# Second attention: the value product in eight groups of two heads, and key chunks of 128 instead of 125

**Profiler page.** One profiled execution on the slowest core, in us unless ns is written; L12 is line 12 of the kernel. 1 busy time (PEld: TensorE's weight loads), 2 busy tenths in 40 slices (PEclk: granted clock), 3 DMA queues, 4 the chain that ended last, 5 costly groups with the idle time before them and its releaser, 6 DMA issues. The chain is left out here.

```text
span 1754.2 us, 35426 instructions
## 1 busy us (share of the span) xinstructions
PE 1347.2 (77%) x12060; PEld 836.6 (48%) x12061; DVE 1073.9 (61%) x2324; ACT 635.4 (36%) x1163; POOL 438.6 (25%) x359
## 2 busy tenths in 40 slices
PE   4788850790339989999999999999999999704870
PEld 3455540560115545555555555555555556502650
DVE  4455550113646867878778787887878878541332
ACT  2111110340204445454454545445454454501330
POOL 0000007005413223323232232322323221052006
PEclk9899965895569999999999999999999999856995
DMA  5688821533576877676777767767677774021112
GB/s 157 194 280 271 265 62 36 146 99 83 154 176 136 216 144 145 140 143 137 144 138 139 149 137 145 135 136 153 138 142 138 133 152 82 3 85 39 46 40 60
DMA packets 281975, 233.35 MB, mean 133 GB/s; under 512 B 64902, under 2 KB 267278, under 8 KB 281804
## 3 DMA queue, kind: packets, MB, share of 16 engines
q1 hardware_dynamic: 277020, 223.61, 56.1%
q0 software_dynamic: 4096, 6.83, 1.4%
q10 hardware_dynamic: 816, 2.36, 0.3%
HBM read 178.94 MB, written 54.30 MB: 133 GB/s over the span
## 5 line engine op out<-in xcount | busy, mean ns | idle before, releaser
L1348 DVE TENSOR_REDUCE at_mx<-at_psR 112x1 f32<-112x500 f32 x768 | 505.7, 675 | 49.6 <-PE at_psR L1157 25.0
L1251 ACT ACTIVATE at_prob<-at_psS 125x896 f32<-125x896 f32 x384 | 352.2, 917 | 201.2 <-PE at_psS L1191 199.8
L1210 PE MATMUL at_psO<-at_prob,at_val 125*32 125x168 f32 x4608 | 351.4, 317 | 0.4 <-ACT at_prob L1251 0.3
L1157 PE MATMUL at_psR<-at_kst,at_qmx 96*112 96x500 bf16 x768 | 308.8, 403 | 5.0 <-DVE at_mx L1348 1.0
L1191 PEld LDWEIGHTS at_psS<-at_qst,at_kst 120*125 120x125 bf16 x3072 | 221.4, 138 | 63.6 <-issue 53.8
L1191 PE MATMUL at_psS<-at_qst,at_kst 120*125 120x112 bf16 x3072 | 248.1, 224 | 1.9 <-DVE at_qst L1363 1.3
L1409 POOL TENSOR_TENSOR at_kparts<-at_krest,at_zeros 128x500 bf16<-128x500 f32 x95 | 129.4, 1362 | 426.2 <-DVE at_krest L1334 426.2
L1210 PEld LDWEIGHTS at_psO<-at_prob,at_val 125*32 125x32 f32 x4608 | 125.5, 108 | 178.7 <-issue 161.5
L1267 ACT COPY at_val<-at_psR 125x240 f32<-125x240 f32 x192 | 69.0, 359 | 296.1 <-PE at_psR L1162 296.1
L1157 PEld LDWEIGHTS at_psR<-at_kst,at_qmx 96*112 96x112 bf16 x768 | 98.2, 128 | 136.8 <-issue 117.3
L1149 PE MATMUL at_psR<-at_ctxT,at_wkT 128*128 128x500 f32 x192 | 105.8, 635 | 47.0 <-DMA at_ctxT<-in_ctxT 33.4
(11 more groups left out here) (245 smaller groups left out, 1514.3 us busy)
## 6 DMA issues: line engine op xcount, KB each, us to landing
k_parts<-at_kparts SPq DMA_DIRECT2D x288, 125.0 KB
at_kst<-k_parts SPq DMA_DIRECT2D x96, 375.0 KB, 6.7
va_side<-in_ctx SPq DMA_DIRECT2D x32, 768.0 KB, 7.4
va_ctxT<-in_ctxT SPq DMA_DIRECT2D x16, 1500.0 KB, 10.4
at_ctxT<-in_ctxT SPq DMA_DIRECT2D x32, 750.0 KB, 5.2
at_kst<-k_parts SPq DMA_DIRECT2D x96, 250.0 KB, 7.4
at_kst<-k_parts SPq DMA_DIRECT2D x96, 125.0 KB, 8.1
ff_w<-in_L_w SPq DMA_DIRECT2D x32, 256.0 KB, 2.7
```

Source lines behind the costliest of these rows:

```text
L1157: last = nc.tensor.matmul(R[0:PW, 0:KT], qmx[w][:, PW * p:PW * p + PW], kst[w][0:SR, p, KT * i:KT * i + KT], start=True, stop=True)
L1210: last = nc.tensor.matmul(psO[32 * r:32 * r + 32, GW * s:GW * s + GW], val[uu][:, jj, G, :], prob[jj % 2][:, GW * G:GW * G + GW], start=(j ...
L1251: nc.scalar.activation(prob[j % 2][:, 0:QW].rearrange("p (a q) -> p a q", a=2), psS[0:KC, j % 2, :, 0:QW // 2], ACT.Exp).then_inc(s_exp, 1)
L1348: v.reduce_max(mx[:, i, p:p + 1], R[0:PW, 0:KT], axis=AX_X).then_inc(freed, 1)
```

**Timings so far.**

| | before |
|---|---|
| time, median of three runs | 1752.32 us |
| the profiled execution's own time | 1756.41 us |
| span of the profile | 1754.2 us |
| PE busy (12,060 instructions) | 1347.2 us, 77% |
| PE weight loads busy (12,061) | 836.6 us, 48% |
| DVE busy (2,324) | 1073.9 us, 61% |
| ACT busy (1,163) | 635.4 us, 36% |
| POOL busy (359) | 438.6 us, 25% |
| value products, L1210, PE | 4608 records, 351.4 us |
| maxima, L1348, DVE | 768, 505.7 us |

**Reference program.**

```python
B, T, C, S = 32, 56, 128, 1500          # batch, tokens, channels, context rows
NUM_HEADS, HEAD_DIM = 16, 8
q = _split_heads(query_modal @ Wq.T + bq)
k = _split_heads(key_value_modal @ Wk.T + bk)
v = _split_heads(key_value_modal @ Wv.T + bv)
scores = jnp.einsum('bhnd,bhmd->bhnm', q, k) * HEAD_DIM ** (-0.5)
attn = jax.nn.softmax(scores, axis=-1)
x = jnp.einsum('bhnm,bhmd->bhnd', attn, v)
x = x.transpose(0, 2, 1, 3).reshape(query_modal.shape)
return x @ Wo.T + bo
```

**Change tried.** The values go in eight groups of two heads (`NG = 8`, `GW = 112`), in two rounds over the four blocks of `psO`. The value tile of a group has 16 value columns and one column of ones, and is 17 wide instead of 32; one product a group stays. The chunks have 128 keys, eleven full ones and a last one of 92. The gathering of the own rows has two steps instead of three, and so has the product with `sel`. A unit of values is copied by one instruction instead of two (the last unit by two, for its two chunk sizes). `prob` no longer has the padding columns of the sixth group.

```diff
-NG = 6
-GW = 3 * T
+NG = NPAIR
+GW = 2 * T
...
+    VW = 2 * HD + 1
...
-        val = [sp.sb(f"val{u}", [KC, NCH, NG, 32]) for u in range(2)]
-        prob = [sp.sb(f"prob{u}", [KC, NG * GW]) for u in range(2)]
+        val = [sp.sb(f"val{u}", [P, NCH, NG, VW]) for u in range(2)]
+        prob = [sp.sb(f"prob{u}", [P, QW]) for u in range(2)]
...
                         for r in range(2):
-                            c0 = KC * (2 * idx + r)
-                            last = nc.tensor.matmul(R[0:KC, C * r:C * r + C], ctxT[w][:, c0:c0 + KC], wvT[:],
+                            c0 = P * (2 * idx + r)
+                            n = min(P, S - c0)
+                            last = nc.tensor.matmul(R[0:n, C * r:C * r + C], ctxT[w][:, c0:c0 + n], wvT[:],
                                                     start=True, stop=True)
...
-                        for r in range(3):
+                        for r in range(2):
                             last = nc.tensor.matmul(R[:, 0:2 * T].rearrange("p (s t) -> p s t", s=2),
-                                                    sel[:, r, :], sums[:, :, r, :], start=(r == 0), stop=(r == 2))
+                                                    sel[:, r, :], sums[:, :, r, :], start=(r == 0), stop=(r == 1))
...
                         for p in range(NPAIR):
-                            last = nc.tensor.matmul(psS[0:KC, j % 2, p // 4, PW * (p % 4):PW * (p % 4) + PW],
-                                                    kst[u][:, p, KC * j:KC * j + KC], qst[u][:, PW * p:PW * p + PW],
+                            last = nc.tensor.matmul(psS[0:n, j % 2, p // 4, PW * (p % 4):PW * (p % 4) + PW],
+                                                    kst[u][:, p, P * j:P * j + n], qst[u][:, PW * p:PW * p + PW],
                                                     start=True, stop=True)
...
                             r, s = G % 4, G // 4
                             if G == 4 and j < 10 and waiting:
                                 form(waiting.pop(0))
-                            last = nc.tensor.matmul(psO[32 * r:32 * r + 32, GW * s:GW * s + GW],
-                                                    val[uu][:, jj, G, :], prob[jj % 2][:, GW * G:GW * G + GW],
+                            last = nc.tensor.matmul(psO[32 * r:32 * r + VW, GW * s:GW * s + GW],
+                                                    val[uu][0:n, jj, G, :], prob[jj % 2][0:n, GW * G:GW * G + GW],
                                                     start=(jj == 0 and s == 0), stop=(jj == NCH - 1),
                                                     skip_group_check=True)
...
-                        nc.scalar.activation(prob[j % 2][:, 0:QW].rearrange("p (a q) -> p a q", a=2),
-                                             psS[0:KC, j % 2, :, 0:QW // 2], ACT.Exp).then_inc(s_exp, 1)
+                        n = min(P, S - P * j)
+                        nc.scalar.activation(prob[j % 2][0:n, :].rearrange("p (a q) -> p a q", a=2),
+                                             psS[0:n, j % 2, :, 0:QW // 2], ACT.Exp).then_inc(s_exp, 1)
...
-                            got = unit.ps[0:KC, 0:2 * C].rearrange("p (r c) -> p r c", r=2)
-                            dst, whole = val[w][:, 2 * idx:2 * idx + 2], 24 * (NG - 1)
-                            nc.scalar.copy(dst[:, :, 0:NG - 1, 0:24],
-                                           got[:, :, 0:whole].rearrange("p r (g e) -> p r g e", e=24))
-                            nc.scalar.copy(dst[:, :, NG - 1, 0:HD], got[:, :, whole:C]).then_inc(s_free[unit.bank], 1)
+                            parts = ((P, 0, 2),) if idx < 5 else ((P, 0, 1), (S - P * (NCH - 1), 1, 2))
+                            for n, r0, r1 in parts:
+                                got = unit.ps[0:n, C * r0:C * r1].rearrange("p (r g e) -> p r g e", r=r1 - r0, g=NG)
+                                copied = nc.scalar.copy(val[w][0:n, 2 * idx + r0:2 * idx + r1, :, 0:2 * HD], got)
+                            copied.then_inc(s_free[unit.bank], 1)
...
-                        v.tensor_copy(sums[:], psO[:, 0:2 * GW].rearrange("p (s r t) -> p s r t", s=2, r=3)
+                        v.tensor_copy(sums[:], psO[:, 0:2 * GW].rearrange("p (s r t) -> p s r t", s=2, r=2)
                                       ).then_inc(s_ou, 1)
...
-                        for r in (1, 2):
-                            dve.wait_ge(s_do, 3 * (b - 1) + r)
-                            v.scalar_tensor_tensor(out=mine[:], in0=sums[:, :, r, :], scalar=own[:, r:r + 1],
-                                                   in1=mine[:], op0=ALU.mult, op1=ALU.add).then_inc(s_do, 1)
+                        dve.wait_ge(s_do, 2 * (b - 1) + 1)
+                        v.scalar_tensor_tensor(out=mine[:], in0=sums[:, :, 1, :], scalar=own[:, 1:2],
+                                               in1=mine[:], op0=ALU.mult, op1=ALU.add).then_inc(s_do, 1)
...
-        s, j, r = h // 12, h // 3 % 4, h % 3
+        s, j, r = h // 8, h // 2 % 4, h % 2
```

More of the change, by code:

```diff
@@ L907, in attention @@
         woT = sp.sb("woT", [P, 2, C])
-        sel, own = sp.sb("sel", [P, 3, P]), sp.sb("own", [P, 3])
+        sel, own = sp.sb("sel", [P, 2, P]), sp.sb("own", [P, 2])
         qmask = sp.sb("qmask", [SR, QW], BF16)
@@ L937, in attention @@
         mparts = sp.sb("mparts", [PW, 3, NPAIR], BF16)
-        sums = sp.sb("sums", [P, 2, 3, T])
+        sums = sp.sb("sums", [P, 2, 2, T])
         mine, recip, attn = (sp.sb(n, [P, 2, T]) for n in ("mine", "recip", "attn"))
@@ L1180, in body @@
                 for j in range(NCH):
-                    g = NCH * b + j
+                    g, n = NCH * b + j, min(P, S - P * j)
                     if has(b, 0, B - 1):
@@ L1200, in body @@
                         jj, uu = (j - 1, u) if j else (NCH - 1, w)
+                        n = min(P, S - P * jj)
                         pe.wait_ge(s_exp, g)
@@ L1277, in _ @@
             v.memset(kst[0][SR:SR + MR, 0, :], 1.0).then_inc(s_one, 1)
-            for u in range(2):
-                v.memset(prob[u][:, QW:NG * GW], 1.0)
             def queries(part):
@@ L1352, in body @@
                             unit.read(dve)
-                            dve.wait_ge(s_do, 3 * b)
+                            dve.wait_ge(s_do, 2 * b)
                             v.tensor_tensor(attn[:], mine[:], recip[:], ALU.mult).then_inc(s_on, 1)
@@ L1817, in layouts @@
     for h in range(H):
-        s, j, r = h // 12, h // 3 % 4, h % 3
+        s, j, r = h // 8, h // 2 % 4, h % 2
         placed[32 * j + 8 * r:32 * j + 8 * r + HD, s] = woT[HD * h:HD * h + HD]
     a["L1_W_oT"] = placed
-    own, sel = np.zeros((P, 3), np.float32), np.zeros((P, 3, P), np.float32)
+    own, sel = np.zeros((P, 2), np.float32), np.zeros((P, 2, P), np.float32)
     for j in range(4):
-        for r in range(3):
+        for r in range(2):
             own[32 * j + 8 * r:32 * j + 8 * r + 8, r] = 1
-            sel[32 * j + 24, r, 32 * j + 8 * r:32 * j + 8 * r + 8] = 1
-        sel[32 * j + 24, 0, 32 * j + 24:32 * j + 32] = 1
+            sel[32 * j + 16, r, 32 * j + 8 * r:32 * j + 8 * r + 8] = 1
+        sel[32 * j + 16, 0, 32 * j + 16:32 * j + 32] = 1
     a["pair_rows"] = np.zeros((P, NPAIR, 2 * T), np.float32)
```

**Outcome.** New time over old: 0.9649, so faster.

The changed kernel took 1693.82 us, median of four runs (1689.77 to 1702.54 us), against 1754.84 us for the kernel before beside it; the ratio is 0.9649, 95% interval 0.9595 to 0.9703. The profiled execution took 1689.77 us with a span of 1687.5 us. The forecast was 1684 us, 1658 to 1714 us.

The account below looks back on a forecast made before the run. TensorE was taken to bound the second attention, VectorE close behind; 0.95, 0.6 and 0.7 us gave 2.2 us for each of about 31 batch elements, 68 us, so 1684 us, 8 times in 10 between 1658 and 1714 us.

Parts of the forecast that it names:

- The direction and the main cause: Second attention: TensorE bounds it and value products stream 112 columns instead of 168; faster by over 1%, chance 0.90.
- The value product's saving: TensorE, each chunk: time goes with the columns, 0.79 to 0.53 us, 0.26 less, 3.1 us in twelve chunks.
- 128 keys instead of 125 add nothing: Chunks of the second attention: they stay twelve, and the wider ones add nothing to score products and exponentials.
- The floor of the maxima: VectorE after the keys' work: twelve maxima run without a gap in 8.31 us, so no gain was counted there.
- The later terms: Behind the twelve maxima: 0.6 us in later steps of three maxima and 0.7 us in the last four chunks.
- The steps of three maxima: Later steps of a batch element, behind the twelve maxima in a row: 0.6 us less.
- The last four chunks: End of a batch element: 0.7 us less of 1.0 us offered, because the context load must land before the keys' products.
- VectorE's saving ahead of the maxima: One 0.83 us gathering pass goes and the sums copy is about 0.13 us shorter: together 0.95 us.
- The wait of TensorE ahead of the sums product: TensorE waits 0.96 us for VectorE there; VectorE's saving of 0.95 us falls just at that place.
- The wait for the context: Last four chunks: the context load, 5.2 us to landing, must be there before the keys' products, limiting the gain to 0.7 us.
- The strongest rival: Value product set by loads and products: sixteen records 1.00 us, 1.6 us more an element, 1800 us; slower by over 1%: 0.04.

**Why the prediction was right, and which of its steps were not.**

**The direction and the main cause were right.** Where the change acts TensorE set the pace: before, one batch element of the second attention took 31.10 us, nearly without scatter, and TensorE stood idle for little but 0.96 us of it. The kernel is 3.5% faster (1693.82 us against 1754.84 us, ratio 0.9649, interval 0.9595 to 0.9703; 1684 us was forecast) mainly because a round of the value product over the four column groups of the array streams 112 columns instead of 168 and takes 0.32 us instead of 0.42 us. With the eight groups alone, chunks of 125 keys kept, the kernel took 1701.82 us against 1755.79 us for the kernel before, and its shortest elements 28.98 us instead of 31.10 us. Loading 32 weight columns instead of 17 in the changed kernel left it at 1696.49 us, with rounds of 0.33 us and its shortest elements 0.17 us longer, so the columns that stream make the gain, and the narrower load little or none of it. The groups also shortened the gathering and the sums product (TensorE's part of it from 0.85 to 0.63 us). No run separates that from the value product, but all of it lies ahead of the twelve maxima in a row, and only 0.50 us of the 2.56 us was gained there; the other 2.06 us came behind it. The Trainium skill, page "TensorE: Matmul & The Clock Gate", section "Part 3: Packing small matmuls — row/col tiling", has products in different column groups run concurrently; the traces agree: eight records of about 260 ns fit in 0.32 us.

**The value product's saving was sized too large: 0.26 us a chunk forecast, 0.18 to 0.20 us measured.** It was scaled with the columns from 0.79 us. That start-to-start time had a wait in it, for VectorE, and the same place took 0.81 us after; without a wait, two rounds in a row took 0.69 us before and 0.51 us after. And a round is not proportional to its columns: two thirds of them took 0.32 of 0.42 us, and before, a second round with two of the four column groups in use took 0.41 us, nearly as long as a full one.

**"128 keys instead of 125 add nothing" was wrong.** They shorten the score products. The weight load ahead of each score product fell from 138 to 98 ns at 128 columns, while one of 92 columns in the same kernel took 121 ns, and eight score products went from 0.50 to 0.40 us ahead of the keys and from 0.45 to 0.39 us ahead of a maximum: about 0.9 us over the twelve chunks. With chunks of 128 and the six old groups the kernel took 1739.85 us against 1755.79 us (ratio 0.9909, 0.9878 to 0.9941), and its elements 30.53 us. That is the second cause, about 0.4 to 0.6 us of an element (0.44 us less gained when only the chunks are put back, 0.57 us gained when they alone are changed). The same page of the Trainium skill, section "Weight-path perf modes — Fast Weight Load (FWL) and DoubleRow", says that a fast weight load is on when there are 128 weights and the type is not float32. By that rule the three keys more are what turns it on; the traces agree (98 ns against 138 ns), and the float32 loads of the value projection took 187 ns with 125 columns and 191 ns with 128.

**The floor of the maxima was misread.** The forecast took twelve maxima in 8.31 us without a gap for VectorE's own pace, and gave no gain there. After, the same twelve took 7.71 us, 0.64 us each instead of 0.69 us. VectorE's own pace is faster: where nothing holds it, the instruction behind a maximum starts 0.59 us after it (before: 1006.28 and 1006.87 us). The rows seemed to touch one another because TensorE delivered them at nearly that pace and the pauses between them, under 0.1 us each, do not show in a merged row; such a row does not tell who sets its beat. This was 0.60 us of an element. VectorE is the limit only at the entry to that stretch: there TensorE has a new wait of 0.45 us for a maximum in each of 27 elements, 12.1 us in 800 us, and in the element shown TensorE then runs without a wait until the twelve are over.

**The later terms came out near their sizes.** The steps of three maxima and the output between them were to give 0.6 us and gave 0.70 us, or 0.80 us where nothing disturbed. The last four chunks were to give 0.7 us, capped by the load of the context; they gave 0.66 us where the context was in time and 0.39 us in an element that waited for it.

**VectorE's saving ahead of the maxima was sized at 0.95 us; it is 0.50 us.** The copy of the sums is 0.12 us shorter (0.51 to 0.39 us), as forecast. The pass that went was priced with the mean of two, 0.83 us. They were not alike. The summary of that line before:

```profile
L1319 DVE SCALAR_TENSOR_TENSOR at_mine<-at_sums,at_own,at_mine x64: 333/335/1304, 563.6 to 1515.2; 128x112 f32<-128x112 f32 x64
```

One of each pair takes 1.3 us and the other 0.335 us, and the change took away a short one. The passes left are held back while GpSimd splits the keys. In the kernel before, the timelines of GpSimd and of VectorE then:

```profile
1006.52 1.58 POOL L1409 TENSOR_TENSOR at_kparts<-at_krest,at_zeros 128x500 bf16<-128x500 f32 x1 [12.96 <-DVE at_krest L1334]
1008.25 1.14 POOL L1412 TENSOR_TENSOR at_kparts<-at_krest,at_kparts 128x500 bf16<-128x500 f32 x1
```

```profile
1006.87 1.32 DVE L1316 TENSOR_SCALAR at_mine<-at_sums,at_own 128x112 f32<-128x112 f32 x1
```

With GpSimd made to wait until the gathering is over, the two passes took 0.27 and 0.34 us instead of 1.32 and 1.30 us and the changed kernel fell to 1672.9 us. The page "GPSIMD Engine Reference", section "1. Specifications", of the Trainium skill says that GpSimd shares its memory interfaces with VectorE and contends with its instructions that have two SBUF inputs or run in a two-port mode. The traces agree as far as they go: the maxima, which read PSUM, keep their 675 ns in the kernel before and in the changed one. The wait of TensorE ahead of the sums product, which the forecast had going, stayed at 1.00 us; with GpSimd held back it was gone.

**A part was given back, in two ways of which one was forecast.** Undisturbed, an element takes 28.54 us, 2.56 us less; the mean over 31 intervals is 1.92 us less, where 2.2 us was forecast. The wait for the context was foreseen, as a cap on the last four chunks: between 600 and 1400 us it went from 6.8 us in two waits to 13.4 us in ten, and the last stretch of an element is on average 0.36 us longer than undisturbed (26 elements, from the third on). Not foreseen was GpSimd's mask of the queries. It starts when their transfer has landed; before, it was over when VectorE copied the current ones (0.385 us median), in the shorter element it runs into that copy, which took up to 1.63 us. With the mask held until after the copy, the copy took 0.38 us every time and the changed kernel 1684.65 us. Part of what the change won on TensorE was lost there, about 0.3 us of an element.

**The strongest rival, that the number of loads and products sets the value product, fell.** It had sixteen records at 1.00 us; they took 0.51 us. That the forecast landed within 10 us is partly luck, because its errors cancel: 0.26 for 0.19 us a chunk and 0.95 for 0.50 us were too large, the score loads, the maxima and the slower copy were left out.

The second interval between sums copies is long in both kernels (39.63 us before, 37.76 us after). The trace of the kernel before shows what goes with it: two loads of the mixture of experts' weights (2816 and 1536 KB) start just ahead of it and take 16.3 and 19.8 us to landing, the load of the context takes 9.9 us where 5.2 us is the median, TensorE waits 6.6 us for it, and from 626 to 631 us its granted clock is 0.50 (1.2 GHz), after 6.6 us in which it ran nothing. No run moved these loads. What stays open is what the kernel would take without the waits for the context, and with both delays of GpSimd together; neither was tried.

**What to carry to other kernels.**

Measure a step from start to start only where nothing waits in it, and look at the spread of a group before its mean is used: two instructions of one line can differ by a factor of four because of what runs beside them. When an engine ahead of a consumer gets faster, ask first whether the consumer's unbroken row was its own pace, and then which other engine's work will now slide beside an instruction that it slows. If a bfloat16 weight tile is a few columns short of 128, see what a full one costs.

**What the runs showed of the hardware that was not expected.**

- A bfloat16 weight load of 128 columns took 98 ns, one of 125 columns 138 ns, one of 92 columns 121 ns; float32 loads for the value projection took 187 ns with 125 columns and 191 ns with 128.
- Eight records in four column groups took 0.42 us for 168 columns with loads of 32 columns. For 112 columns they took 0.33 us with loads of 32 and 0.32 us with loads of 17. Four records in two column groups took 0.41 us for 168 columns.
- A VectorE pass over 112 float32 elements a partition took 0.27 to 0.34 us alone and 1.3 us beside GpSimd; a bfloat16 copy of 896 elements took 0.38 us alone and up to 2.06 us beside it; a maximum over 500 elements from PSUM took 0.66 to 0.68 us in both cases.
